# Weighted sums of two key chunks in one visit: the attention loop of a fourth layer

## What was changed

In the steps 2, 4 and 6 (t % CH == 0) TensorE makes the weighted sums of the two steps before, both chunks of a group after each other; at step 0 of the next slot it makes those of the last two steps. In the odd steps it makes none. Nothing else is edited.

```diff
--- before.py
+++ after.py
@@ -489,10 +489,12 @@
                             mm.then_inc(scored2, 2)
                         if i == (OPS - 1 if l3 else OPS // 2 - 1):
 
-                            if t >= 1 and n < 8 and exists(it, n):
-                                weigh(it, n, t - 1)
+                            if t and t % CH == 0 and n < 8 and exists(it, n):
+                                for ch in range(CH):
+                                    weigh(it, n, t - CH + ch)
                             if t == 0 and exists(it, n - 1):
-                                weigh(it, n - 1, STEPS - 1)
+                                for ch in range(CH):
+                                    weigh(it, n - 1, STEPS - CH + ch)
                         for j, (at, what, m) in enumerate(todo):
                             for part, after in enumerate(at):
                                 if after == k:
```

## The computation

```python
a = _layer_norm(audio_kv, ln_gamma, ln_beta)
Q = (hidden_states @ Wq.T).reshape(B, Tt, HEADS, HEAD_DIM).transpose(0, 2, 1, 3)
K = (a @ Wk.T).reshape(B, Ta, HEADS, HEAD_DIM).transpose(0, 2, 1, 3)
V = (a @ Wv.T).reshape(B, Ta, HEADS, HEAD_DIM).transpose(0, 2, 1, 3)
scores = jnp.einsum('bhtd,bhsd->bhts', Q, K) * scale
scores = jnp.where(mask, scores, jnp.float32(-jnp.inf))
attn = jax.nn.softmax(scores, axis=-1)
out = jnp.einsum('bhts,bhsd->bhtd', attn, V)
out = out.transpose(0, 2, 1, 3).reshape(B, Tt, D)
return hidden_states + jnp.tanh(gate) * (out @ Wo.T)
```

## Baseline

| what | value |
|---|---|
| time, median of 3 runs | 4201.46 us (4196.14 to 4202.84) |
| profiled execution, its time | 4203.16 us |
| profiled execution, its span | 4201.4 us |
| mean granted TensorE clock | 0.955 |
| busy over the span: TensorE, VectorE, ScalarE, GpSimd | 91%, 54%, 38%, 19% |
| fourth layer, 3900 to 3950 us: TensorE, VectorE, ScalarE busy | 47.66, 15.93, 19.05 us |
| granted clock in that stretch | 1.00 |
| 3650 to 4120 us: TensorE waits at L424 for l_lo (L618) | 9.4 us, 8 times |
| same stretch: at L411 for l_an (L635) | 6.0 us, 8 times |
| same stretch: at L487 for l_pT (L562) | 3.2 us, 7 times |

### Profiler output for the unedited kernel

The page is one execution under the profiler, slowest core; times in us unless marked ns, Lnnn a source line. Parts: engine busy times, 40 slices in busy tenths (PEclk is TensorE's granted clock), DMA queues, the critical chain, the costliest instruction groups (busy, mean ns, idle before and its releaser), DMA issues. The chain is left out here.

```text
span 4201.4 us, 57424 instructions
## 1 busy us (share of the span) xinstructions
PE 3828.4 (91%) x19776; PEld 2677.1 (64%) x19776; DVE 2248.2 (54%) x4755; ACT 1599.8 (38%) x2985; POOL 790.5 (19%) x441
## 2 busy tenths in 40 slices
PE   7999689999899998989999899998969999748996
PEld 2333278888788886878888788886823333236663
DVE  6777265555655555465555655555356667223331
ACT  3777533223332233133223332233126666613342
POOL 2121121111211112121111211112122332320000
PEclk8999889999999999999999999999979999979998
DMA  7676321010110101110111111110065665256663
GB/s 197 190 201 172 109 66 39 29 45 31 41 45 23 45 28 61 63 63 29 39 45 31 41 35 33 45 38 31 30 185 154 166 165 148 79 150 151 161 162 90
DMA packets 258445, 362.80 MB, mean 86 GB/s; under 512 B 28833, under 2 KB 138689, under 8 KB 257745
## 3 DMA queue, kind: packets, MB, share of 16 engines
q1 hardware_dynamic: 238704, 341.88, 28.9%
q10 hardware_dynamic: 19584, 18.88, 1.4%
HBM read 255.50 MB, written 105.17 MB: 86 GB/s over the span
## 5 line engine op out<-in xcount | busy, mean ns | idle before, releaser
L1378 DVE TENSOR_REDUCE l_nmax<-l_R 128x2 f32<-128x1024 f32 x512 | 608.9, 1220 | 284.4 <-PE l_R L1171 282.1
L2019 ACT ACTIVATE l_probs<-l_S,l_nmax 128x257 f32<-128x257 f32 x512 | 244.0, 477 | 1082.9 <-DVE l_nmax L2206 1080.7
L2104 POOL TENSOR_TENSOR l_w<-l_raw,l_w 128x1024 fp32r<-128x1024 f32 x128 | 305.5, 2388 | 1734.6 <-ACT l_w L2003 1734.6
L1289 ACT ACTIVATE l_pT<-l_R 128x1024 f32<-128x1024 f32 x512 | 509.2, 1025 | 180.4 <-PE l_R L1182 175.8
L2206 DVE TENSOR_REDUCE l_nmax<-l_S 128x1 f32<-128x257 f32 x512 | 214.8, 419 | 248.3 <-PE l_S L1861 245.3
L1861 PE MATMUL l_S<-l_k,l_q 128*128 128x257 f32 x1024 | 305.3, 379 | 2.2 <-DVE l_q L2188 2.2
L1481 PE MATMUL l_G<-l_w,l_ctx_hi 128*128 128x256 f32 x1024 | 305.0, 298 | 0.0
L1481 PE MATMUL l_G<-l_hid_hi,l_w 128*128 128x512 f32 x640 | 277.5, 434 | 20.4 <-DVE l_hid_lo L1689 20.4
L1482 PE MATMUL l_G<-l_w,l_ctx_hi 128*128 128x256 f32 x1024 | 289.1, 282 | 0.0
L1483 PE MATMUL l_G<-l_w,l_ctx_lo 128*128 128x256 f32 x1024 | 288.1, 281 | 0.0
L1171 PE MATMUL l_R<-l_ks,l_qs 48*128 48x512 f32 (+1 forms) x1024 | 235.0, 460 | 51.4 <-DMA l_ks<-l_parts 22.4
(11 more groups left out here) (224 smaller groups left out, 7819.9 us busy)
## 6 DMA issues: line engine op xcount, KB each, us to landing
l_parts<-l_hi SPq DMA_DIRECT2D x128, 256.0 KB, 3.8
l_qs<-l_parts SPq DMA_DIRECT2D x64, 384.0 KB
l_ks<-l_parts SPq DMA_DIRECT2D x64, 384.0 KB
l_parts<-l_lo SPq DMA_DIRECT2D x64, 256.0 KB, 5.7
l_o_rows<-l_oT SPq DMA_DIRECT2D x64, 256.0 KB, 7.6
l_raw<-in_L_xattn_wk_dram SPq DMA_DIRECT2D x32, 512.0 KB
l_raw<-in_L_xattn_wv_dram SPq DMA_DIRECT2D x32, 512.0 KB, 7.2
l_raw<-in_L_xattn_wq_dram SPq DMA_DIRECT2D x32, 512.0 KB, 5.3
```

The source lines that it names most:

```text
L1289: act.activation(pT[:, k % NP, :, :], ring[ring_at["E", n, u] % RING][:, :, :], ACT.Exp, scale=SCALE).then_inc(expd, 1)
L1378: dve.tensor_reduce(nmax[:, hp // 4, hp % 4, :, qt], ring[ring_at["S", n + 1, u] % RING][:, :, :], AX.X, ALU.max, negate=True)\
L2019: act.activation(probs[:, s % 4, :], S[s % 2][:, 0:KEYS], ACT.Exp, bias=nmax[:, s % 4:s % 4 + 1], accum_out=rsum[:, s % 4:s % 4 + 1]).then ...
L2104: pool.tensor_tensor(w[kind][1], r, w[kind][0].bitcast(F32), ALU.subtract).then_inc(w_lo[kind], 1)
```

## Expected

TensorE, busy 47.6 of every 50 us in the fourth layer, was taken to set the pace. Seven batches at about +0.5 us gave +3.6 us, the last one +0.9 us: 4201.5 + 4.5 = 4206 us, range 4197 to 4214.

## Timing with the edit

Change in run time: +0.21%.

The changed kernel takes 4209.29 us (median of 20 runs, 4200.9 to 4218.08), the kernel before 4200.84 us (20 runs, 4189.47 to 4208.03): a ratio of 1.0021, 95% interval 1.0013 to 1.0030. It is 8 to 9 us slower, 0.21%.

What follows compares the result with a forecast made beforehand.

Steps and rivals of the forecast that it cites:

- The price of a transition: At the ends of TensorE's visits in the fourth layer: two visits cost 2 × 1.1 us, a double one 2.0 us.
- The rigid chain behind the visit after the tenth operation: Mid-batch, ScalarE, then VectorE and the next exponentials wait for that visit's end; the double visit makes this 0.9 us later.
- Nothing gained at the start of a slot: Near a batch's start TensorE already waits 0.41 us for the normalised context, which swallows the 0.2 us saved: 0.
- The other two mergers save 0.2 us each: At each of the two remaining mergers of a batch the saved transition counts in full: -0.2 us.
- The failed step: At the twelfth step of scores, the 1.1 us taken out become idle time; about +0.5 us per batch, +3.6 us over seven.
- The last batch costs +0.9 us: In the last batch maxima and sums go out after the first visit, and the end hangs on their DMA chain: +0.9 us.
- The way to the faster side: Behind the ninth visit, ScalarE's copies queue on their own and have slack, so transitions are saved in full: 4195 us.

## Afterwards

### Why the prediction was right about the direction and short on the size

A few words first. A visit is TensorE's work on the weighted sums of one chunk of 128 keys, 1.0 us. The change merged pairs of visits into double ones, four per batch. A slot is the stretch from one batch's first transposed maxima to the next one's, about 50 us. The exponent scores are the products that ScalarE turns into exponentials; there are 16 groups of them in a slot.

The prediction was 4206 us, 4 to 5 us more than before; the kernel got 8 to 9 us slower (4209.3 us, ratio 1.0021, interval 1.0013 to 1.0030). The time lies in the predicted range (4197 to 4214), but the measured 0.21% lies just outside what was given as likeliest, a difference within 0.2% (chance 0.68), in the class that had 0.24; the interval reaches into both. A part of the loss came by a way that the prediction didn't have, and savings that it put too low made up for some of it. That the forecast lies no further off is partly luck.

**The main cause.** Merging the third group's two visits takes a visit of 1 us out of a stretch in which TensorE waits for others anyway. Behind the visit that ends the second group, ScalarE must copy O, the k split and the maxima and issue DMAs, and then VectorE and the next exponentials come in turn; TensorE's thirteenth exponent scores start 3.33 to 3.40 us after that visit's end in the steady slots before the change, and 3.35 to 3.39 us after it. Before, the visit in question filled that stretch. Now TensorE waits 1.14 us for the maxima and then 0.5 us for the exponentials, and that visit's end comes 0.9 us later. Right behind the two waits TensorE's granted clock fell to 0.50 (1.2 GHz) in 4 of 6 slots, in both profiles of the change, while the next output product ran: one of 3.60 us then takes 4.8 to 5.3 us. In the first of the two profiles the fourth layer grew by 9.0 us (494.5 to 503.5 us). Its last five full slots have 6.1 us of that, of which the long products are 4.6 us, and the last batch has 3.0 us. The slot ahead of these five also had a long product but is hardly longer (51.4 us before, 51.6 us after), since before the change its first 4 us ran at the lower clock instead.

What shows it: with the third group's merger alone, the kernel took 4205.3 us against 4198.2 us (ratio 1.0019), and with the other three mergers alone 4197.9 us (ratio 1.0002). With the third group's alone the slots at full clock were 0.7 to 0.8 us longer than before, which is the stretch behind the second group's visit, and two of six had the lower clock; with all four mergers the other three give that 0.7 us back, and the clock is what is left in the steady slots. With the whole change and the emptied stretch filled by a visit of unused products, none of six slots had such a long product, and four steady slots took 200.6 us instead of 203.8 and 204.3 us, although TensorE did more. In two profiles of the kernel before, none of the slots has such a long first output product. So the merger is shown as the cause of the loss, and the clock as the cause of the long slots. How much of the whole time goes by way of the clock is not shown: the filled kernel still took 4206.7 us, some 8 us above the kernel before and only 3 us under the change.

Point by point:

- **The price of a transition** (0.1 us at each end of a visit, so 0.2 us saved per merger): right as far as it goes, but one part was missing. The double visit takes 1.87 us, two single ones 1.00 each, and the matmuls ahead of each take 0.1 us more. What was left out is that the work right behind a visit is slower by another 0.1 us (the 16 instructions of a projection take 3.72 instead of 3.62 us), so a merger saves 0.3 us. The Trainium skill, page "TensorEngine Tiling (Array Packing)", says under "Key Properties" that a switch of the tiling mode drains the engine; these rows agree, with about 0.1 us ahead of a visit, 0.1 us at its end and 0.1 us in the work behind it. (A visit is 8 matmuls in 16 instructions; the prediction called them 16 matmuls, which changes no number.)
- **The rigid chain behind the visit after the tenth operation** (the prediction called it the ninth; the double visit's extra 0.9 us goes straight into the slot, and the visit taken out behind it becomes idle time): right. Up to the thirteenth exponent scores that part of a slot grew by 0.84 us (8.53 to 9.37 us from the second product for k).
- **Nothing gained at the start of a slot**, since TensorE waits there for the normalised context: right; the wait is still 0.40 us, and this part changed by 0.06 us (6.81 to 6.75 us).
- **The other two mergers save 0.2 us each**: too small, they gave 0.33 and 0.31 us. So an undisturbed slot costs +0.14 us (50.16 to 50.30 us) and not +0.5 us, and seven of them would have made 1 us and not 3.6. (Seven times 0.5 is 3.5.)
- **The failed step: that the longer wait costs only its own length.** The prediction turned the missing visit into idle time and left the clock at its full level, as it was in all steady slots before. Where the clock fell, a slot takes 51.8 to 52.4 us instead of 50.0 to 50.5 us. The sum had +3.6 us for seven slots; the last five full slots alone grew by 6.1 us (250.2 to 256.3 us), of which the long products are 4.6 us. The Trainium skill, page "TensorE: Matmul & The Clock Gate", tells under "A second HAM failure mode: psum-queue depth-cycling" of a kernel whose short idle times between groups of matmuls made the clock go up and down. These traces agree: two waits of 1.14 and 0.5 us with 0.5 us of matmuls between them were followed by the lower level in 8 of 12 slots of the change, and in 2 of 6 with the third group's merger alone. A wait of 0.5 us in the same place without the longer one ahead of it was followed by it in none of 24 slots.
- **The last batch costs +0.9 us** because its maxima and sums go out after the double visit: the stretch up to its first output product grew by 0.1 to 0.5 us (20.6 and 20.9 us to 21.0 and 21.1). The whole last batch takes 68.7 and 68.6 us against 65.7 and 67.0 us, partly because its last products ran at a granted clock of 0.73 instead of 0.87 and 0.85. The 0.73 came in all four profiles with the third group's merger and in none of the three without it. By what way that merger would cause it stays open.
- **The way to the faster side** (the chain isn't rigid, all transitions are saved, 4195 us): it didn't occur. With the three harmless mergers alone the steady slots did become 0.73 us shorter, but the whole time was the same as before.

### What to carry to other kernels

Before work is moved to save a transition, ask at its old place what TensorE was waiting for there: in a stretch that another engine's chain sets, work is free (with 1 us of unused products in it a slot took 50.0 to 50.3 us, as it did without them where the clock stayed full), and taking it out saves nothing. A longer wait can cost more than its length, because the granted clock may fall behind it, and it then slows the dense products that follow; when a slot's period comes in two sizes, look at the clock column of each. With several equal edits in one change, split them: here one of four carried the loss (7 us alone), and the other three were neutral in time.

### What the runs showed of the hardware

- The order of work alone doesn't decide whether the clock falls: the same order of instructions, with waits equal to 0.01 to 0.1 us, kept 1.00 in one batch and fell to 0.50 in the next (products of 3.60 and 5.29 us). In one profile of the change the fourth and seventh slot of eight were spared, in the other the fourth and sixth. Nor do three profiles look like plain chance: with the third group's merger alone the second and fifth slots fell again, and the fourth was spared again. What decides it stays open.
- The clock also fell behind waits of 1.14 and 0.21 us, in the first slot of all three profiles with that merger and without the filling, for some 3 us. That slot took 45.4 to 45.6 us, no longer than the 45.9 and 46.4 us before, since TensorE ends it waiting for a DMA.
- Two waits of 0.53 and 0.98 us with 0.5 us of matmuls between them, with the three other mergers alone, left it at 1.00 (one slot).
- TensorE kept the full clock behind the waits in all six slots when 8 unused matmuls (16 instructions, 1.07 us) stood in the place of the 1.14 us wait, and the wait of 0.5 us behind them stayed.
- In two profiled runs of the kernel before, the difference of the whole time came from ahead of the fourth layer: it took 494.5 and 495.1 us, and the whole spans were 4201.4 and 4190.5 us.
